# Graph attention with routed experts: moving a norm's shift to ScalarE, moving the epsilon pass on GpSimd, and two waits of GpSimd for VectorE

## The chip, the cores and the metric

The kernel runs on one core of one Trainium2 chip. The metric is the time of one execution on the device in microseconds (us). Lower is better.

## The reference

The input x is 16 graphs of 512 nodes with 128 channels; adj is 16 matrices of 512 x 512 weights, all in float32.

```python
xn = layernorm(x)
q, k, v = xn @ Wq.T, xn @ Wk.T, xn @ Wv.T            # 8 heads of 16
scores = einsum('bhqd,bhkd->bhqk', q, k) / 4 + log(adj + 1e-6)[:, None]
x = x + softmax(scores) @ v (heads joined) @ Wo.T + bo
xn = layernorm(x)
probs = softmax(xn @ router_w.T)                      # 8 experts, the best 2 of each node
x = x + sum over the 2 experts of gate * ((silu(xn @ w1.T) * (xn @ w3.T)) @ w2.T)
```

## The kernel before

There are four stages. The projections (up to about 104 us) make q, k, v. The attention stage (to about 712 us) goes graph by graph, and also does the second norm, the routing and the writing of rows by expert. The expert stage multiplies blocks of 256 rows, and the combine stage adds the two results of each node.

The change is in the attention stage. Its work is laid out in **windows**, one for each graph b, run by `every_window`: b = -1 to 18, each of 16 **slots** s. Each engine has its own `body(b, n, u, scores, maxima, tail, route, rows)` that walks the slots in order; the five flags say which parts a window has. Windows 3 to 14 have all of them. A window works on several graphs at once: the scores of graph b (`scores`), the row maxima of graph b + 1 (`maxima`), the output, the residual and the second norm of graph b - 1 (`tail`), the routing of b - 2 (`route`), and the writing of the rows of b - 3 (`rows`).

A slot is one key tile and one pair of heads:

- TensorE (PE) makes two 128 x 512 score tiles (L1058), and in the six `MASK_SLOTS` (0, 1, 4, 8, 9, 12) first adds the logarithm of adj as a matmul (L1052). It makes the scores for the maxima of the next graph (L1072). In even slots it multiplies by v the weights of slots s - 4 and s - 3 (`values`, L1018). So the products of slots 6 and 7 are used in slot 10, those of 10 and 11 in slot 14.
- ScalarE (ACT) takes the exponential of both score tiles (L796) into the ring `ex` ("weights"). The score tile of head h in slot s can be written only when the exponential of the same h in slot s - 1 is done.
- In the other ten slots adj is not added as a logarithm but multiplied: GpSimd (POOL) does it in `POOL_SLOTS` 2, 3, 6, 7, 10, 11, 14, 15 (`product`, L690), VectorE (DVE) in 5 and 13 (L967). VectorE adds the 1e-6 on its way. For GpSimd it is added ahead, in place, by one pass over the odd key tiles of adj (L714, "the epsilon pass"), in slot 5 of the window before.
- VectorE reduces the maxima of every slot (L960), and in slot 6, second half, subtracts the rounded logarithm of adj from the whole one for the next graph (`split_log`, L842, "the split").
- GpSimd also issues the eight indirect DMAs that write rows by expert (`scatter`, L700), in slots 0, 1, 4, 4, 5, 5, 8, 9.

The second norm: VectorE finishes mean and variance in slot 10 (`norm_stats`). ScalarE makes log(var + eps) in slot 11 (L735) and rstd = exp(-0.5 ...) in slot 12 (L739). VectorE makes -mean * rstd in slot 12 (`norm_shift`, L889), between the two halves of `normalise`. ScalarE applies scale and shift in slot 13 with four activations, one for each tile of nodes (`norm`, L756), and then goes on to the exponentials of slot 14. Windows 4 to 13 are a loop on each engine (two windows a turn), in which the address of x in L756 is worked out by a register instruction ahead of each activation; the other windows are written out.

All engines run their instructions in the order written, and wait for each other by semaphores only.

Of the kernel before, what the change touches and what calls it, by code (L numbers as in the profile page):

```python
# [25 lines left out]
ALU = mybir.AluOpType  # L26
ACT = mybir.ActivationFunctionType
AX = mybir.AxisListType

P = 128  # L30
# [3 lines left out]
TILES = NODES // P  # L34
# [10 lines left out]
ADJ_EPS = 1e-6  # L45
# [25 lines left out]
N_POOL, N_DVE = len(POOL_SLOTS), len(DVE_SLOTS)  # L71
# [8 lines left out]
def wait_alone(eng, m, sem, value):  # L80


    if not isinstance(value, int):
        value = eng.to_reg(value)
    if not isinstance(value, int) or value > 0:
        eng.wait_ge(m.ident_ready, 1)
        eng.wait_ge(sem, value)  # L87
# [444 lines left out]
def stage_attention(nc, ctx, m, adj_d, qk_d, rows_d, w13_d, w2_d):  # L532
# [5 lines left out]
    def sb(name, shape, dt=F32):  # L538
        return ctx.enter_context(nc.sbuf_tensor(name, shape, dt))
# [21 lines left out]
    log_var = sb("ln2_log_var", [P, TILES])  # L561
    ln_eps = sb("ln2_eps", [P, 1])
    rstd = sb("ln2_rstd", [P, TILES])
    minus_mean = sb("ln2_minus_mean_rstd", [P, TILES])
    xn = sb("xn2", [P, 2, TILES, WIDE])
    xnT = sb("xn2_T", [P, NODES])
    lmax = sb("minus_max_logit", [P, TILES])
# [113 lines left out]
    def gpsimd(pool):  # L681
        pool.memset(eps[:, :], ADJ_EPS).then_inc(eps_ready, 1)
        pool.memset(ln_eps[:, :], LN_EPS).then_inc(eps_ready, 1)
        tables.empty_rows(pool)

        def product(b, u, s):
            if s == POOL_SLOTS[0]:
                pool.wait_ge(adj_ready, b + 1)
            pool.wait_ge(exp_ready, EXPS * b + 2 * s + 2)
            pool.tensor_tensor(ex[:, s % RING, :, :], ex[:, s % RING, :, :],  # L690
                               adj[:, u, s % HALF // 2, :].unsqueeze(1).to_broadcast([P, 2, NODES]),
                               ALU.mult).then_inc(made_pool, 1)

        def scatter(c, cu, i):

            if i == 0:
                wait_alone(pool, m, marked, c + 1)
                wait_alone(pool, m, pos_ready, c + 1)
            t, k = i // TOP, i % TOP
            pool.indirect_dma_start(  # L700
                rows_d[:, :], bass.IndirectOffsetOnAxis(ap=pos2[:, cu, t, k:k + 1], axis=0),
                xn[:, cu, t, :], None).then_inc(scattered[cu], 16)

        def body(b, n, u, scores, maxima, tail, route, rows):
            v, nv = 1 - u, n + u
            for s in range(SLOTS):
                if scores and s in POOL_SLOTS:
                    product(b, u, s)
                for i, at in enumerate(SCATTER_SLOTS):
                    if rows and s == at:  # L710
                        scatter(b - 3, 1 - u, i)
                if maxima and s == 5:
                    wait_alone(pool, m, adj_loaded[v], 16 * nv + 16)
                    pool.tensor_scalar(adj[:, v, 1::2, :], adj[:, v, 1::2, :], ADJ_EPS, 1.0,  # L714
                                       ALU.add, ALU.mult).then_inc(adj_ready, 1)
        every_window(body)(pool)
        for u in (0, 1):
            pool.wait_ge(scattered[u], 16 * TILES * TOP * GRAPHS // 2)

    def scalar(act):  # L720
# [10 lines left out]
        def invert(c, k):  # L731

            if k == 0:
                act.wait_ge(mv_ready, c + 1)
                act.activation(log_var[:, :], mv[:, :, 1], ACT.Ln, bias=ln_eps[:, 0:1]  # L735
                               ).then_inc(var_read, 1)
            if k == 1:
                act.wait_ge(var_read, c + 1)
                act.activation(rstd[:, :], log_var[:, :], ACT.Exp, scale=-0.5).then_inc(rstd_ready, 1)  # L739

        def mark_rows(c, cu):
            act.wait_ge(chosen, CHOICE * c + 2)
# [9 lines left out]
        def norm(c, cn, cu):  # L752
            wait_alone(act, m, scattered[cu], 16 * TILES * TOP * cn)
            wait_alone(act, m, shift_ready, c + 1)
            for t in range(TILES):
                last = act.activation(xn[:, cu, t, 0:HID], m.x[:, c * TILES + t, :], ACT.Identity,  # L756
                                      bias=minus_mean[:, t:t + 1], scale=rstd[:, t:t + 1])
            last.then_inc(xn_ready, 1)

        def place_v(b, u):  # L760
# [22 lines left out]
        def body(b, n, u, scores, maxima, tail, route, rows):  # L783
            for s in range(SLOTS):
# [28 lines left out]
                if s == 7 and tail:  # L813
                    act.wait_ge(at_psum, b)
                    wait_pos(act, wo_psum, b - 1)
                    act.copy(anT[:, :], MISC).then_inc(at_ready, 1)
                if s == 13 and tail:
                    norm(b - 1, n - (1 - u), 1 - u)
                if s == 11 and maxima:
# [11 lines left out]
    def vector(dve):  # L831
# [43 lines left out]
        def norm_stats(c, k):  # L875
# [5 lines left out]
            if k == 1:  # L881
# [1 line left out]
                for t in range(TILES):  # L883
                    last = dve.bn_aggr(mv[:, t, :], stats[:, t, :])
                last.then_inc(mv_ready, 1)

        def norm_shift(c):
            dve.wait_ge(rstd_ready, c + 1)
            dve.scalar_tensor_tensor(minus_mean[:, :], mv[:, :, 0], -1.0, rstd[:, :],  # L889
                                     ALU.mult, ALU.mult).then_inc(shift_ready, 1)  # L890

        lg = MISC[:, 0:TILES * EXPERTS].rearrange("p (t e) -> p t e", e=EXPERTS)

# [58 lines left out]
        def body(b, n, u, scores, maxima, tail, route, rows):  # L952
            for s in range(SLOTS):

                for half in (0, 1):
# [32 lines left out]
                        pick_rows(b - 2, u, PICK_AT.index((s, half)))  # L988
                    if scores and s == 12:
                        normalise(b, 0, half)  # L990
                    if tail and s == 12 and half == 0:
                        norm_shift(b - 1)
        every_window(body)(dve)
        dve.wait_ge(pos_ready, GRAPHS)
        tables.vector(dve)
# [577 lines left out]
```

## Time and profile before

| | |
|---|---|
| median of 3 runs | 1065.41 us (1065.21 to 1069.03) |
| the profiled execution | 1064.56 us, span 1062.8 us |
| PE busy | 892.1 us (84%) |
| DVE busy | 808.3 us (76%) |
| POOL busy | 680.7 us (64%) |
| ACT busy | 561.7 us (53%) |
| mean granted TensorE clock | 0.923 |

The shares are means over four stages with different limits. The time outside the span is 1.76 us. In the profile, busy time is time in which an engine executes; idle time is given with what ended it. The granted clock is the share of TensorE's full speed that was granted, 1.00 or 0.50 at any moment.

### The profile page before, as it was taken

The numbers are of one execution on the slowest core, as the hardware profiler recorded it, in microseconds if no ns is written. First come the engines' busy times: TensorE is split into PE (matmuls) and PEld (weight loads), VectorE is DVE, ScalarE is ACT, GpSimd is POOL, SyncE is SP. The second block draws the span as 40 slices with busy tenths as digits, with TensorE's granted clock in tenths as the row PEclk, the third lists the DMA queues.
The fourth block names the chain that finished last, engine by engine and source line by source line (L and its number), as shares of the span: only waits on it lengthen the run. The fifth ranks groups of instructions, "written<-read, shape, count | busy, mean of one in ns | idle before, by whom it ended". The sixth has DMA issues, their size and how long they took to land. (4 is left out here: it accounts for less than half of the span.)

```text
span 1062.8 us, 21786 instructions
## 1 busy us (share of the span) xinstructions
PE 892.1 (84%) x5634; PEld 556.6 (52%) x5634; DVE 808.3 (76%) x1791; ACT 561.7 (53%) x1181; POOL 680.7 (64%) x479
## 2 busy tenths in 40 slices
PE   5866999999989988999899989618999999999800
PEld 3542334444444443444344434218999999999800
DVE  7968768888778778777887783247888988998746
ACT  6541646777666667675767676403333333333334
POOL 4540656687788788877887888652555555555534
PEclk9995879999999999999999999758999999999955
DMA  5985122134223331323132210036777777777367
GB/s 180 331 278 183 64 77 94 52 101 111 86 61 105 90 100 55 113 88 95 60 114 85 71 61 19 25 118 197 217 215 215 223 216 213 218 221 218 124 223 255
DMA packets 76740, 148.13 MB, mean 139 GB/s; under 512 B 17312, under 2 KB 38560, under 8 KB 74656
## 3 DMA queue, kind: packets, MB, share of 16 engines
q1 hardware_dynamic: 68000, 129.73, 40.9%
q0 software_dynamic: 8704, 17.97, 4.8%
q8 instruction: 16, 0.26, 0.1%
q14 instruction: 20, 0.16, 0.1%
HBM read 106.99 MB, written 40.13 MB: 138 GB/s over the span
## 5 line engine op out<-in xcount | busy, mean ns | idle before, releaser
L690 POOL TENSOR_TENSOR weights<-weights,adj_T 128x1024 f32<-128x1024 f32 x128 | 306.2, 2415 | 124.6 <-ACT weights L796 123.3
L796 ACT ACTIVATE weights<-psum 128x512 f32<-128x512 f32 x512 | 277.7, 595 | 185.4 <-PE psum L1058 183.9
L960 DVE TENSOR_REDUCE minus_max<-psum 128x2 f32<-128x1024 f32 x256 | 307.9, 1218 | 78.4 <-PE psum L1072 76.9
L1239 POOL DMA_INDIRECT outs_by_choice<-block_out,row_of_result x144 | 158.7, 1102 | 141.7 <-issue 61.0
L1058 PE MATMUL psum<-q_stack,k_stack 50*128 50x512 f32 x512 | 163.3, 515 | 21.3 <-ACT weights L796 19.7
L1355 PE MATMUL psum<-block_T_parts,w_parts 128*128 128x256 f32 x1296 | 175.8, 290 | 4.1 <-DVE block_T_parts L1266 2.9
L1355 PEld LDWEIGHTS psum<-block_T_parts,w_parts 128*128 128x128 f32 x1296 | 160.7, 192 | 13.4 <-DVE block_T_parts L1266 8.1
L700 POOL DMA_INDIRECT rows_by_expert<-xn,row_index x128 | 136.8, 1069 | 34.5 <-issue 31.6
L1018 PE MATMUL psum<-weights,v_pad 128*32 128x512 f32 x1024 | 141.8, 627 | 16.1 <-POOL weights L690 16.0
L1058 PEld LDWEIGHTS psum<-q_stack,k_stack 50*128 50x128 f32 x512 | 63.3, 189 | 169.6 <-ACT weights L796 114.1
L1072 PE MATMUL psum<-k_stack,q_stack 48*128 48x512 f32 x512 | 130.8, 442 | 11.7 <-DVE minus_max L960 8.8
L1052 PE MATMUL psum<-log_adj_T,four_ident 128*128 128x512 f32 x384 | 124.2, 448 | 6.4 <-ACT weights L796 5.4
L1383 ACT COPY block_T<-psum 128x256 f32<-128x256 f32 x72 | 26.8, 372 | 181.5 <-PE psum L1344 174.8
L1368 PE MATMUL psum<-weights 128*128 128x128 f32 x864 | 108.4, 275 | 0.6 <-DVE weights L1296 0.6
L1368 PEld LDWEIGHTS psum<-weights 128*128 128x128 f32 x864 | 102.1, 192 | 0.8 <-DVE weights L1296 0.7
L1052 PEld LDWEIGHTS psum<-log_adj_T,four_ident 128*128 128x128 f32 x384 | 67.3, 202 | 55.8 <-ACT weights L796 44.5
L1296 DVE TENSOR_TENSOR weights<-weights,psum 128x768 f32<-128x768 f32 x72 | 68.7, 954 | 3.1 <-ACT weights L1391 2.6
L1072 PEld LDWEIGHTS psum<-k_stack,q_stack 48*128 48x128 f32 x512 | 56.8, 199 | 18.8 <-DVE minus_max L960 12.9
L1391 ACT ACTIVATE weights<-psum 128x768 f32<-128x768 f32 x72 | 58.7, 816 | 2.0 <-PE psum L1355 2.0
L1018 PEld LDWEIGHTS psum<-weights,v_pad 128*32 128x32 f32 x1024 | 20.5, 110 | 65.1 <-issue 38.5
L1470 DVE SCALAR_TENSOR_TENSOR results_of_choices<-results_of_choices,gates 128x128 f32<-128x128 f32 x64 | 28.1, 500 | 24.2 <-ACT results_of_choices L1460 24.1
L1344 PE MATMUL psum<-ident,block_rows 128*128 128x128 f32 x144 | 28.0, 277 | 20.1 <-DMA block_rows<-rows_by_expert 20.1
(143 smaller groups left out, 1062.9 us busy)
## 6 DMA issues: line engine op xcount, KB each, us to landing
qk_parts_dram<-weights SPq DMA_DIRECT2D x16, 1024.0 KB, 5.0
adj_T<-adjT SPq DMA_DIRECT2D x16, 1024.0 KB, 5.1
w_block<-w SPq DMA_DIRECT2D x36, 384.0 KB, 3.2
weights<-w SPq DMA_DIRECT2D x72, 192.0 KB, 2.6
weights<-w SPq DMA_DIRECT2D x36, 384.0 KB, 3.4
q_stack<-qk_parts_dram SPq DMA_DIRECT2D x192, 64.0 KB, 2.2
k_stack<-qk_parts_dram SPq DMA_DIRECT2D x192, 64.0 KB, 2.2
block_rows<-rows_by_expert SPq DMA_DIRECT2D x72, 130.0 KB, 3.0
```

Source lines behind the costliest of these rows:

```text
L690: pool.tensor_tensor(ex[:, s % RING, :, :], ex[:, s % RING, :, :], adj[:, u, s % HALF // 2, :].unsqueeze(1).to_broadcast([P, 2, NODES]), A ...
L700: pool.indirect_dma_start(rows_d[:, :], bass.IndirectOffsetOnAxis(ap=pos2[:, cu, t, k:k + 1], axis=0), xn[:, cu, t, :], None).then_inc(sca ...
L796: act.activation(ex[:, s % RING, h, :], ST[h], ACT.Exp, scale=DH ** -0.5).then_inc(exp_ready, 1)
L960: dve.tensor_reduce(mx[:, 2 * (1 - u) + g, col:col + HALF + 1:HALF], SM[s % 2], AX.X, ALU.max, negate=True).then_inc(max_done, 1)
L1018: last = pe.matmul(OT[32 * head:32 * head + 32, :], vp[:, vu, t, g * GROUP + head, :], ex[:, (s + j // 2) % RING, j % 2, :], start=(t == 0 ...
L1052: pe.matmul(ST[h], ident4[:, :], mask[:, u, part, kt // 2, :], start=(part == 0), stop=False)
L1058: pe.matmul(ST[h], ks[row:row + ROWS + SHIFTS, buf, pair, kt * P:(kt + 1) * P], qs[row:row + ROWS + SHIFTS, buf, pair, :], start=not maske ...
L1072: last = pe.matmul(SM[s % 2][:, h, :], qs[row:row + ROWS, buf, pair, qt * P:(qt + 1) * P], ks[row:row + ROWS, buf, pair, :], start=True, s ...
L1239: pool.indirect_dma_start(outs_d[:, :], bass.IndirectOffsetOnAxis(ap=dest[:, q, t:t + 1], axis=0), yr[:, q, t, :], None).then_inc(y_out[q] ...
L1296: dve.tensor_tensor(hid[:, q % 2, :, :], act1[:, q % 2, :, :], H[q % 2][:, :, BLOCK:2 * BLOCK], ALU.mult).then_inc(hid_ready, 1)
L1355: last = pe.matmul(H[q % 2][:, t, a * BLOCK:(a + 1) * BLOCK], w13_parts[:, q % 2, w, c:c + P], xT_parts[:, q % 2, x, :], start=(i == 0), s ...
L1368: last = pe.matmul(Y[:, t2 * P:(t2 + 1) * P], hid[:, (q - 1) % 2, t, t2 * P:(t2 + 1) * P], w2[:, (q - 1) % DEEP, t, :], start=(t == 0), st ...
```

## The change

There are four edits.

1. `norm_shift` goes from VectorE. On ScalarE, slot 11 gets one more activation on 4 elements (minus the mean), and slot 13, right before `norm`, gets four activations on one element of each partition with a scale read from `rstd`; the last of them signals `shift_ready`.
2. The epsilon pass for graph b goes from slot 5 of window b - 1 to slot 1 of window b, after the indirect DMA of slot 1 and ahead of the product of slot 2.
3. GpSimd's product of slot 6 waits for the split of the same window (where there are maxima).
4. GpSimd's product of slot 14 waits for VectorE's product of slot 13.

```diff
@@ GpSimd
-            v, nv = 1 - u, n + u
             for s in range(SLOTS):
                 if scores and s in POOL_SLOTS:
+                    if s == 6 and maxima:
+                        pool.wait_ge(mask_ready, b + 2)
+                    if s == 14:
+                        pool.wait_ge(made_dve, N_DVE * b + N_DVE)
                     product(b, u, s)
...
-                if maxima and s == 5:
-                    wait_alone(pool, m, adj_loaded[v], 16 * nv + 16)
-                    pool.tensor_scalar(adj[:, v, 1::2, :], adj[:, v, 1::2, :], ADJ_EPS, 1.0,
+                if scores and s == 1:
+                    wait_alone(pool, m, adj_loaded[u], 16 * n + 16)
+                    pool.tensor_scalar(adj[:, u, 1::2, :], adj[:, u, 1::2, :], ADJ_EPS, 1.0,
                                        ALU.add, ALU.mult).then_inc(adj_ready, 1)
@@ ScalarE
                 act.activation(log_var[:, :], mv[:, :, 1], ACT.Ln, bias=ln_eps[:, 0:1]
                                ).then_inc(var_read, 1)
+                act.activation(minus_mean[:, 0, :], mv[:, :, 0], ACT.Copy, scale=-1.0)
...
+            if k == 2:
+                act.wait_ge(rstd_ready, c + 1)
+                for t in range(TILES):
+                    last = act.activation(minus_mean[:, 1, t:t + 1], minus_mean[:, 0, t:t + 1],
+                                          ACT.Copy, scale=rstd[:, t:t + 1])
+                last.then_inc(shift_ready, 1)
...
-                                      bias=minus_mean[:, t:t + 1], scale=rstd[:, t:t + 1])
+                                      bias=minus_mean[:, 1, t:t + 1], scale=rstd[:, t:t + 1])
...
+                if s == 13 and tail:
+                    invert(b - 1, 2)
                 if s == 13 and tail:
                     norm(b - 1, n - (1 - u), 1 - u)
@@ VectorE
-        def norm_shift(c):
-            dve.wait_ge(rstd_ready, c + 1)
-            dve.scalar_tensor_tensor(minus_mean[:, :], mv[:, :, 0], -1.0, rstd[:, :],
-                                     ALU.mult, ALU.mult).then_inc(shift_ready, 1)
...
-                    if tail and s == 12 and half == 0:
-                        norm_shift(b - 1)
```

## Rows read from the trace of the kernel before

**Rows 1.** Waits, 320 to 650 us: waiter, awaited, total us, times, longest.
```profile
PE psum L1018 <- POOL weights L690: 11.4, 9, 1.3
```

**Rows 2.** From split to split, windows 6 and 7: stretch, length, PE/PEld/DVE/ACT/POOL busy, clock, DMA.
```profile
333.89:370.56 36.67, 33.69 (x193) 14.86 (x192) 28.21 (x56) 24.23 (x53) 28.86 (x18) 0.95 0.30 88
370.56:405.73 35.17, 32.17 (x193) 14.55 (x193) 28.22 (x57) 24.29 (x53) 28.94 (x18) 1.00 0.31 90
```

**Rows 3.** Timeline, slots 6 to 10 of window 8: start, us, engine, line, [idle before].
```profile
405.73 1.22 DVE L842 TENSOR_TENSOR log_adj_T<-log_adj_whole,log_adj_T 128x1024 fp32r<-128x1024 f32 x1
406.52 1.33 POOL L714 TENSOR_SCALAR adj_T<-adj_T 128x1024 f32<-128x1024 f32 x1
407.93 4.71 POOL L690 TENSOR_TENSOR weights<-weights,adj_T 128x1024 f32<-128x1024 f32 x2
412.69 1.06 PE L1018 MATMUL psum<-weights,v_pad 128*32 128x512 f32 x8 [1.31 <-POOL weights L690]
```

**Rows 4.** Timeline, combine stage: a hand-over from VectorE to GpSimd.
```profile
1056.94 1.88 DVE L1470 SCALAR_TENSOR_TENSOR results_of_choices<-results_of_choices,gates 128x128 f32<-128x128 f32 x3
1059.00 1.26 POOL L1482 TENSOR_TENSOR result<-results_of_choices,x_all 128x512 f32<-128x512 f32 x1 [0.86 <-DVE results_of_choices L1470]
```

**Rows 5.** The epsilon pass by its line: ns min/median/max, first and last start.
```profile
L714 POOL TENSOR_SCALAR adj_T<-adj_T x16: 1046/1320/1335, 86.8 to 622.1; 128x1024 f32<-128x1024 f32 x16
```

**Rows 6.** Timeline of GpSimd, the product of slot 2 in windows 8 and 15.
```profile
395.91 2.37 POOL L690 TENSOR_TENSOR weights<-weights,adj_T 128x1024 f32<-128x1024 f32 x1 [1.15 <-ACT weights L796]
...
646.18 4.69 POOL L690 TENSOR_TENSOR weights<-weights,adj_T 128x1024 f32<-128x1024 f32 x2 [0.82 <-ACT weights L796]
```

**Rows 7.** Timeline, slots 13 to 15 of window 8, and `norm` of window 14.
```profile
418.20 1.08 ACT L796 ACTIVATE weights<-psum 128x512 f32<-128x512 f32 x2 [0.39 <-PE psum L1058]
419.23 0.63 DVE L889 SCALAR_TENSOR_TENSOR ln_minus_mean_rstd<-ln_mean_var,ln_rstd 128x4 f32<-128x4 f32 x1
420.08 1.65 ACT L756 ACTIVATE xn<-x_all,ln_minus_mean_rstd,ln_rstd 128x128 f32 x4 [0.79 <-DVE ln_minus_mean_rstd L889]
422.26 0.98 PE L1058 MATMUL psum<-q_stack,k_stack 50*128 50x512 f32 x2 [1.19 <-ACT weights L796]
...
635.54 1.65 ACT L756 ACTIVATE xn<-x_all,ln_minus_mean_rstd,ln_rstd 128x128 f32<-128x128 f32 x4 [0.66 <-DVE ln_minus_mean_rstd L889]
```

**Rows 8.** ScalarE: two lines of instructions; three copies in the chain; a timeline.
```profile
L1460 ACT ACTIVATE results_of_choices<-results_of_choices,gates x64: 384/386/402, 1018.9 to 1056.1; 128x128 f32<-128x128 f32 x64
...
L756 ACTq FUSED_REGOPS  x40: 55/58/65, 274.7 to 600.7; - x40
...
1034.25 0.97 ACT results_of_choices L1460 x3
...
685.87 0.30 ACT L735 ACTIVATE ln_log_var<-ln_mean_var,ln_eps 128x4 f32<-128x4 f32 x1 [3.50 <-DVE ln_mean_var L884]
686.19 0.20 ACT L739 ACTIVATE ln_rstd<-ln_log_var 128x4 f32<-128x4 f32 x1
686.30 0.18 ACT L750 CAST row_index<-row_float 128x8 uint32<-128x8 f32 x1
```

**Rows 9.** Timeline, `norm` of window 1.
```profile
171.03 1.65 ACT L756 ACTIVATE xn<-x_all,ln_minus_mean_rstd,ln_rstd 128x128 f32<-128x128 f32 x4 [0.18 <-DVE ln_minus_mean_rstd L889]
```

**Rows 10.** Timeline, slots 6 to 10 of window 2.
```profile
192.20 1.96 DVE L842 TENSOR_TENSOR log_adj_T<-log_adj_whole,log_adj_T 128x1024 fp32r<-128x1024 f32 x1
197.77 1.06 PE L1018 MATMUL psum<-weights,v_pad 128*32 128x512 f32 x8
```

**Rows 11.** Timeline, end of window 0; the stretches from split to split, windows 0 to 2.
```profile
133.35 3.34 DVE L967 SCALAR_TENSOR_TENSOR weights<-adj_T,weights 128x1024 f32<-128x1024 f32 x1
137.97 0.80 PE L1072 MATMUL psum<-k_stack,q_stack 48*128 48x512 f32 x2 [1.61 <-DVE minus_max L960]
...
118.54:158.22 39.68, 36.22 (x168) 14.71 (x168) 27.83 (x26) 21.70 (x42) 22.75 (x10) 0.83 0.22 68
158.22:192.20 33.98, 32.85 (x189) 15.13 (x188) 28.32 (x54) 24.64 (x52) 21.55 (x10) 1.00 0.26 81
```

More of the change, by code:

```diff
@@ L563, in stage_attention @@
     rstd = sb("ln2_rstd", [P, TILES])
-    minus_mean = sb("ln2_minus_mean_rstd", [P, TILES])
+    minus_mean = sb("ln2_minus_mean_rstd", [P, 2, TILES])
     xn = sb("xn2", [P, 2, TILES, WIDE])
```

## The prediction

> **What bounds the kernel now.** I read the table of engines first: PE is busy 84% of the span, more than any other, and the edits all lie in the attention stage. So the question is what PE waits for there. I then read the waits of the steady stretch. The one that this change can reach without doubt is PE's wait for GpSimd's product: 11.4 us in nine times, 1.3 us each [rows 1]. The reader should see that it comes once in each window, not spread out. Third, I cut the stretch 260 to 621 us at the start of each split, which gives ten pieces. Six take 36.6 to 36.7 us at a mean clock of 0.95, four take 35.2 us at 1.00; one of each is shown [rows 2]. VectorE, ScalarE and GpSimd have the same busy time in both kinds, so the 1.5 us are TensorE's: a short stretch at half its speed. Fourth, the timelines of single windows, which tell what is late where.
>
> In slots 5 to 10 GpSimd works without a gap: its scatters done, it takes the epsilon pass from 406.52 to 407.85 and the products of slots 6 and 7 to 407.93 + 4.71 = 412.64; PE, idle for 1.31, starts at 412.69 [rows 3]. So the epsilon pass stands on the path that sets the window. The second stop of PE is in slot 15, 1.19 us behind the exponential of slot 14, which stands behind `norm` on ScalarE, which stood 0.79 us idle for VectorE's shift [rows 7].
>
> **The change, part by part.** The sum is made for the profiled execution, 1064.56 us; that is 0.85 below the median, 1065.41, and I leave the difference in the range.
>
> *The epsilon pass leaves slot 5, and the product of slot 6 waits for the split.* Windows 3 to 14, twelve of them. Without the pass GpSimd could go on at 406.52. The split ends at 405.73 + 1.22 = 406.95. The hand-over from VectorE to GpSimd is the gap from 1056.94 + 1.88 = 1058.82 to 1059.00, 0.18 us [rows 4]. The product of slot 6 then starts at 407.13 and not at 407.93: 0.80 us earlier. PE's idle time falls from 1.31 to 0.51, and everything behind it is fed by PE or by GpSimd, so it all moves with it: 12 x 0.80 = 9.6 us less. Bounds: nothing, if another engine takes over the wait; 1.31 x 12 = 15.7, if PE's whole idle time went. I keep 9.6, since all three times are read in one window. The wait itself costs little here: the split has begun 0.7 us before GpSimd is free. Behind it on GpSimd stand both products and the scatters of slots 8 and 9, and PE's `values` of slots 10 and 14 wait for them; all of them come 0.80 earlier than now.
>
> *The epsilon pass in slot 1.* By its line it takes 1.05 at least and 1.32 in the middle [rows 5]; the 1.32 are in slot 5, where it starts while the split still runs [rows 3]. In slot 1 the room is GpSimd's idle time ahead of the product of slot 2: 1.15 us in window 8, whose predecessor lost nothing to the clock, more in the others; 0.82 in window 15 [rows 6]. With 0.07 to start, 1.12 fits. If it took 1.32 it would push slot 2 by 0.24, and this would be taken up by the time that GpSimd now waits for the split, 407.13 - 406.52 = 0.61. So nothing in windows 3 to 14. Window 15 has no split to wait for and no pass today: 1.12 + 0.05 - 0.82 = +0.35 us.
> VectorE's instructions at that time reduce from PSUM. The Trainium skill (SBUF — State Buffer, "Who interferes with whom") says that a VectorE instruction contends with GpSimd's reads only when it has two SBUF inputs; by that rule the pass takes its 1.05 in slot 1. The sum is the same with 1.32.
>
> *The shift on ScalarE.* VectorE loses L889, and nothing waits for VectorE there: its maxima of slots 12 to 15 are waited for a slot later. On ScalarE, `norm` now follows its own four small activations. Their cost is not in the trace; the nearest row is the activation with a scale from SBUF on 128 elements, 0.386 us, three of which take 0.97, so each next one starts (0.97 - 0.386) / 2 = 0.29 later [rows 8]. Bounds per window for the time from the end of slot 13's exponentials to `norm`. Above: four of these at full size, started 0.10 before the exponential's end as 686.30 is before 686.19 + 0.20 = 686.39, plus 0.03 for a wait on ScalarE's own result (686.17 to 686.19): -0.10 + 3 x 0.29 + 0.39 + 0.03 = 1.19. Below: activations on 4 elements without a scale from SBUF, 0.20 long and 0.11 apart: -0.10 + 0.33 + 0.20 + 0.03 = 0.46. I take 0.77, near the middle, since one element is short like the lower and the scale is like the upper. Today it is 0.66 in window 14, and 0.79 in the loop, window 8 [rows 7]; the 0.13 more are the register instruction ahead of L756 [rows 8] and its start, and they come on top of my sum too, since the wait for the shift stays in front of it. So windows 3 to 14 each get 0.11 longer, 12 x 0.11 = +1.3 (0.46 gives -0.20 each, 1.19 gives +0.53). In windows 1 and 2 VectorE had no GpSimd product beside it and `norm` starts after 0.18 [rows 9]; PE's stop of slot 15 hangs on it there as in window 8, so +0.59 each. Window 15 is much like them, +0.4. Together +2.9. The copy in slot 11 lies in the 0.4 us that ScalarE waits for PE ahead of slot 12: nothing; without that cover 0.2 a window.
> The Trainium skill (ScalarE: Activation LUTs, "What ACT_TABLE_LOAD costs") gives 186 ns for an activation with constants, some 93 ns more for each operand read from SBUF and 93 ns of overlap; an estimate by it is 0.28 for each, 0.19 apart, and 0.78 in all, and the sum would be the same.
>
> *The waits in windows 0 to 2.* There GpSimd gets to its product of slot 6 first, and the split takes 1.96 and not 1.22 [rows 10]. With the wait the products of window 2 end at 192.20 + 1.22 + 0.18 + 4.72 = 198.3, and PE, which has never stopped, wants them at 197.77: +0.6; window 1 by the same sum +0.1; window 0 nothing. The wait of slot 14 finds VectorE's product done in all windows but 0: it ends before the exponential of slot 14, about 0.3 us in window 8. In window 0 the product takes 3.34 instead of 1.22 beside GpSimd, and PE stands 1.61 us for the maximum behind it; from that point on the clock is at half speed for a while: the mean from this split to the next is 0.83, and 1.00 one window later [rows 11]. The wait puts VectorE first: -1.6. If the clock then holds, PE gains more. The one stretch is 39.68 us and the other 33.98, 5.70 apart, of which 1.6 are the stop: up to 4.1 for the clock. Whether it holds no row tells; I take half, 2.05, and keep 0 and 4.1.
>
> *The clock in the steady part.* Six falls of 1.5 us each. The stop ahead of them, at slot 15, gets 0.1 longer by my sum, and the length of a window shifts where it lies; I leave six: 0. Between none and twelve it would be -9 to +9.
>
> **The sum.** -9.6 + 0.35 + 2.9 + 0.7 - 1.6 - 2.05 = -9.3 us, and 1064.56 - 9.3 = 1055.3.
>
> **The rivals.**
> *A. The falls go too.* ScalarE's stop before `norm` was 0.66 us in window 14, and no fall followed; each of the six falls stands behind a stop of 0.77 to 0.79, as in window 8 [rows 7]. If the four activations bring the stop to 0.66 in the loop too, few falls are left: -9.0, and (0.90 - 0.66) x 12 = 2.9 for the shorter stop: 1043.4. Against it: a stop of 0.79 had no fall behind it in windows 7, 9, 11 and 13 either, so the stop is not all of it.
> *B. The path moves over.* PE's idle time at slot 10 is taken over by ScalarE's or VectorE's chain, so the 9.6 don't come: 1064.9. For it: PE also stops for ScalarE in slots 5 to 7 and 15. Against: at slot 10 both had been waiting for PE.
> *C. More stop on ScalarE.* With 1.19 for the four activations: +0.42 x 15 = 6.3, so 1061.6. With a fall in all twelve windows instead: 1064.3.
> *D. The other side: the four activations don't overlap.* Each scale is read from SBUF, and if each waited for the last one to finish, it would be 4 x 0.386 + 0.03 = 1.57, 0.80 more than my 0.77, in fifteen windows: +12, and 1067.3. It decides from about 0.6 more on, where 9.3 us are used up. Against it: the three of row L1460 overlap.
> *E. The edits do nothing measurable:* GpSimd's pass is hidden wherever it stands. PE's 1.31 behind GpSimd speak against it; 1064.
>
> **How the numbers follow.** The forecast, 1050 to 1059.5, has 0.52; A 0.12; B and E 0.10; C 0.19; D 0.07. The range goes from near A to just before D and takes in most of C, with B at its edge: 1045 to 1064.5. 0.5% is 5.3 us, about what a measurement tells from no change; the borders are 1060.1 and 1070.7. Faster: forecast, A and half of C, 0.73. Same: B, E, the rest of C and most of D, 0.23. Slower: the rest of D, with falls besides, 0.04.
>
> **What would show it.** In the profile after: the product of slot 6 starts 0.2 us behind the split's end, and PE's idle time before `values` of slot 10 is about 0.5 us; the epsilon pass takes 1.05 us in slot 1 and the product of slot 2 waits for ScalarE as before; the split takes 1.2 us in every window; `norm` starts 0.8 to 0.9 us behind slot 13's exponentials; VectorE's product of window 0 takes 1.2 us, PE has no stop behind it; windows of 34.5 us at full clock and 36.0 with a fall, about six of these. I am wrong if the small activations take over 1 us together, if another engine ends PE's wait at slot 10, or if the number of falls is far from six.

## The result: slower by 0.7%

The changed kernel takes 1076.95 us (median of 9 runs, 1064.08 to 1080.81), the kernel before 1066.64 (9 runs, 1063.48 to 1069.63). The ratio is 1.0073, 95% interval 1.0044 to 1.0102; it leaves out the slowest of the nine runs of the changed kernel, and the two medians alone are 0.97% apart. The forecast was 1055.3 us with a range of 1045.0 to 1064.5: wrong in sign and outside its range. One of the nine runs of the changed kernel took 1064.08 us, with a mean granted clock of 0.911; the other eight have 0.894 to 0.905.

The profiled execution took 1077.16 us, span 1075.0 us. First the head of its page, to compare with the table of before; the last line is the clock's row of the kernel before.

```profile
span 1075.0 us, 21871 instructions
PE 913.4 (85%) x5634; PEld 569.0 (53%) x5634; DVE 796.5 (74%) x1775; ACT 575.5 (54%) x1261; POOL 670.4 (62%) x479
PEclk9985899999999888988988899757999999999955
...
PEclk9995879999999999999999999758999999999955
```

VectorE and GpSimd got less busy, as they should. TensorE has the same 5634 matmuls and is 21 us busier. That points to its speed, and the row of the granted clock has eights in the steady part where before had nines.

The second view is the stretch from split to split, which answers to [rows 2] and [rows 11]: stretch, length, PE/PEld/DVE/ACT/POOL busy, clock, DMA. The first row is window 0 to 1, then 3 to 4, then windows 5 to 6, 9 to 10 and 10 to 11.

```profile
120.68:153.63 32.95, 30.66 (x168) 12.57 (x168) 24.07 (x27) 21.70 (x42) 19.90 (x9) 1.00 0.28 81
223.86:258.18 34.32, 31.54 (x191) 14.06 (x190) 27.77 (x55) 24.64 (x57) 28.38 (x18) 1.00 0.33 92
...
293.53:332.66 39.13, 37.30 (x207) 17.48 (x204) 28.05 (x56) 26.62 (x60) 27.87 (x17) 0.91 0.29 80
444.89:482.40 37.51, 35.13 (x193) 15.83 (x192) 27.85 (x55) 25.14 (x58) 28.54 (x18) 0.91 0.31 84
482.40:519.95 37.55, 35.24 (x193) 15.87 (x193) 27.85 (x55) 25.17 (x58) 28.59 (x18) 0.91 0.30 86
```

A window at full clock takes 34.32 us (from 3 to 4, the last without a fall), 0.85 less than the 35.17 of before: the edits did what they were meant to do, and a little more. But from window 5 on there is no such window left. The stretch from 5 to 6 takes 39.13 us and each of the eight behind it 37.3 to 37.6, at a clock of 0.91, where before six of ten had 36.7 at 0.95 and four 35.2 at 1.00. The next rows, a stretch before, in and after one fall of the clock, show what the 0.91 is made of. The last row is a fall in the kernel before:

```profile
424.00:461.07 37.07, 34.72 (x192) 15.59 (x192) 27.42 (x55) 24.87 (x57) 28.36 (x17) 0.91 0.32 86
461.07:467.90 6.83, 6.83 (x24) 3.10 (x23) 2.90 (x3) 2.88 (x6) 6.16 (x4) 0.51 0.37 93
467.90:498.60 30.70, 28.37 (x173) 12.75 (x169) 24.98 (x52) 22.31 (x52) 22.38 (x14) 1.00 0.28 83
...
424.26:427.67 3.41, 3.41 (x16) 1.11 (x14) 1.45 (x2) 1.40 (x3) 3.26 (x3) 0.50 0.46 132
```

The clock is at its lower level, 1.2 GHz and not 2.4, for 6.8 us in a window. Before, a fall lasted 3.4 us. It costs 37.51 - 34.32 = 3.2 us, where a fall of before cost 1.5. It comes behind the stop of slot 15 in eight windows in a row, 6 to 13, 37.5 us apart. Window 5 has a short one there, and a long one behind another stop: a load of adj came late, ScalarE stood 1.75 us for it and TensorE 2.07 us for ScalarE, and the fall starts 0.2 us behind.

```profile
288.64 1.15 ACT L781 ACTIVATE log_adj_T<-adj_T,adj_eps 128x1024 fp32r<-128x1024 f32 x1 [1.75 <-DMA adj_T<-adjT]
290.32 1.28 PE L1064 MATMUL psum<-q_stack,k_stack 50*128 50x512 f32 x2 [2.07 <-ACT weights L807]
...
290.48:297.31 6.83, 6.83 (x24) 3.13 (x24) 5.11 (x6) 4.25 (x10) 4.46 (x4) 0.50 0.20 60
```

The ledger, in length of stretches, after minus before: up to the first split +1.5, window -1 to 0 +0.6, 0 to 1 -6.7, 1 to 2 +1.9 (a short fall at 171 us that before did not have), 2 to 3 +1.2, 3 to 4 -0.7, 4 to 5 -1.4, 5 to 6 +2.4, the eight stretches from window 6 to 14 +12.6, the rest +0.9. Together +12.3, and the spans differ by 1075.0 - 1062.8 = 12.2.

Now the stop ahead of slot 15, in window 9, which answers to [rows 7]. The timeline gives start, us, engine, line and [idle before]; L748 are the four small activations, L767 is `norm`, L1064 the scores, L1154 the transposes of the norm's output.

```profile
457.72 0.66 ACT L748 ACTIVATE ln_minus_mean_rstd<-ln_minus_mean_rstd,ln_rstd 128x1 f32<-128x1 f32 x3
458.36 1.06 PE L1024 MATMUL psum<-weights,v_pad 128*32 128x512 f32 x8
458.59 1.65 ACT L767 ACTIVATE xn<-x_all,ln_minus_mean_rstd,ln_rstd 128x128 f32 x4 [0.21 <-ACT ln_minus_mean_rstd L748]
460.77 1.27 PE L1064 MATMUL psum<-q_stack,k_stack 50*128 50x512 f32 x2 [1.35 <-ACT weights L807]
462.40 1.11 PE L1154 MATMUL psum<-ident,xn 128*128 128x128 f32 x4
```

TensorE stands for 1.35 us, and before it stood for 1.19. The fall of the clock starts at 461.1, 0.4 us after the end of this stop; in window 8 of before it started at 424.3, 2.0 us after the stop.

The stop at slot 10, which answers to [rows 3]: the split, GpSimd with its wait for it, then TensorE.

```profile
444.89 1.21 DVE L855 TENSOR_TENSOR log_adj_T<-log_adj_whole,log_adj_T 128x1024 fp32r<-128x1024 f32 x1
446.27 2.38 POOL L690 TENSOR_TENSOR weights<-weights,adj_T 128x1024 f32<-128x1024 f32 x1 [0.66 <-DVE log_adj_T L855]
...
451.03 1.06 PE L1024 MATMUL psum<-weights,v_pad 128*32 128x512 f32 x8 [0.50 <-POOL weights L690]
```

The epsilon pass and the four activations by their lines, and the products of window 0 on VectorE with the split before it, which answer to [rows 5], [rows 8] and [rows 11]:

```profile
L718 POOL TENSOR_SCALAR adj_T<-adj_T x16: 1043/1045/1057, 88.6 to 656.1; 128x1024 f32<-128x1024 f32 x16
...
L748 ACT ACTIVATE ln_minus_mean_rstd<-ln_minus_mean_rstd,ln_rstd x64: 279/288/296, 166.2 to 700.7; 128x1 f32<-128x1 f32 x64
...
120.68 1.22 DVE L855 TENSOR_TENSOR log_adj_T<-log_adj_whole,log_adj_T 128x1024 fp32r<-128x1024 f32 x1
...
135.51 1.22 DVE L975 SCALAR_TENSOR_TENSOR weights<-adj_T,weights 128x1024 f32<-128x1024 f32 x1
```

So the profile already says where the time is. It leaves open why the falls grew: by the longer stop (theory 1), by the shorter window, which puts every stop where a fall follows (theory 2), or by something else. In the same traces the stop of slot 10 speaks against length alone: TensorE stood there for 0.9 to 1.3 us in the loop's windows of before, and no fall followed it.

### The profile page after: what moved, and what is told of

It is laid out like the page before. It is cut to its first block and busy times, and to the rows that moved or that the text cites. A ratio compares the mean times of both kernels' runs of the same rounds, so it can differ in the third digit from the quotient of the medians.

```text
span 1075.0 us, 21871 instructions
## 1 busy us (share of the span) xinstructions
PE 913.4 (85%) x5634; PEld 569.0 (53%) x5634; DVE 796.5 (74%) x1775; ACT 575.5 (54%) x1261; POOL 670.4 (62%) x479
## 5 line engine op out<-in xcount | busy, mean ns | idle before, releaser
L690 POOL TENSOR_TENSOR weights<-weights,adj_T 128x1024 f32<-128x1024 f32 x128 | 301.6, 2378 | 142.7 <-ACT weights L807 113.3
L1064 PE MATMUL psum<-q_stack,k_stack 50*128 50x512 f32 x512 | 166.1, 523 | 26.4 <-ACT weights L807 26.4
L700 POOL DMA_INDIRECT rows_by_expert<-xn,row_index x128 | 135.3, 1057 | 37.5 <-issue 31.5
L1064 PEld LDWEIGHTS psum<-q_stack,k_stack 50*128 50x128 f32 x512 | 64.2, 191 | 174.6 <-ACT weights L807 128.7
L1024 PE MATMUL psum<-weights,v_pad 128*32 128x512 f32 x1024 | 146.7, 647 | 6.6 <-POOL weights L690 6.6
L1078 PE MATMUL psum<-k_stack,q_stack 48*128 48x512 f32 x512 | 134.3, 451 | 9.0 <-DVE minus_max L968 7.9
L1058 PE MATMUL psum<-log_adj_T,four_ident 128*128 128x512 f32 x384 | 127.6, 458 | 6.8 <-ACT weights L807 5.8
L1058 PEld LDWEIGHTS psum<-log_adj_T,four_ident 128*128 128x128 f32 x384 | 69.6, 209 | 60.9 <-ACT weights L807 43.0
L1476 DVE SCALAR_TENSOR_TENSOR results_of_choices<-results_of_choices,gates 128x128 f32<-128x128 f32 x64 | 24.4, 441 | 28.0 <-ACT results_of_choices L1466 28.0
```

The lines of the kernel that those rows point to most:

```text
L700: pool.indirect_dma_start(rows_d[:, :], bass.IndirectOffsetOnAxis(ap=pos2[:, cu, t, k:k + 1], axis=0), xn[:, cu, t, :], None).then_inc(sca ...
L1024: last = pe.matmul(OT[32 * head:32 * head + 32, :], vp[:, vu, t, g * GROUP + head, :], ex[:, (s + j // 2) % RING, j % 2, :], start=(t == 0 ...
L1058: pe.matmul(ST[h], ident4[:, :], mask[:, u, part, kt // 2, :], start=(part == 0), stop=False)
L1064: pe.matmul(ST[h], ks[row:row + ROWS + SHIFTS, buf, pair, kt * P:(kt + 1) * P], qs[row:row + ROWS + SHIFTS, buf, pair, :], start=not maske ...
L1078: last = pe.matmul(SM[s % 2][:, h, :], qs[row:row + ROWS, buf, pair, qt * P:(qt + 1) * P], ks[row:row + ROWS, buf, pair, :], start=True, s ...
```

## The experiments

Falls are counted between the splits of windows 4 and 14, in the one profiled execution of each kernel; its time is not always near the median. A full window is a stretch from split to split without a fall. "Stop" is TensorE's idle time ahead of slot 15 in the loop's windows.

| kernel | median us | ratio to before, 95% | full window | stop | falls: short (3.4 us), long (6.8 us) |
|---|---|---|---|---|---|
| before | 1066.64 | 1 | 35.2 | 1.16-1.19 | 6, 0 |
| changed | 1076.95 | 1.0073 (1.0044-1.0102) | 34.3 | 1.33-1.35 | 1, 9 |
| e1 edits 2, 3, 4 | 1052.70 | 0.9879 (0.9838-0.9921) | 34.3 | 1.13-1.18 | 7, 1 |
| e2 edit 1 | 1073.97 | 1.0086 (1.0064-1.0109) | 35.3 | 1.33-1.35 | 7, 0 |
| e3 edit 4 | 1060.68 | 0.9946 (0.9927-0.9965) | 35.2 | 1.16-1.19 | 4, 2 |
| e4 edits 2, 3 | 1054.64 | 0.9876 (0.985-0.9903) | 34.5 | 1.12-1.17 | 8, 0 |
| e5 changed, filled | 1046.52 | 0.9826 (0.9796-0.9856) | 34.5 | 0.2 | 1, 0 |
| e6 e1, filled | 1042.32 | 0.9797 (0.9768-0.9826) | 34.3 | 0.26 | 1, 0 |
| e7 e1, 2 copies | 1057.47 | 0.994 (0.9904-0.9977) | 34.4 | 1.22-1.27 | 6, 0 |
| e8 before, filled | 1053.64 | 0.9899 (0.9869-0.9929) | 35.2 | 0 | 0, 0 |
| e9 e1, 4 copies | 1075.25 | 1.0089 (1.0049-1.013) | none | 1.42-1.45 | 2, 7 |
| e10 changed, small ones in slot 12 | 1040.77 | 0.978 (0.9731-0.983) | 33.75 | 0.3 | 2, 1 |
| e11 e10, filled | 1034.72 | 0.9733 (0.9685-0.9781) | 33.7 | 0 | 0, 0 |

The stop is that of most windows. Where the shift is on VectorE, one or two windows of e1, e4 and e7 and the first five of e9 had a stop some 0.5 us shorter: there VectorE's shift did not fall beside a product of GpSimd, and took 0.10 us and not 0.6 (e1). e1 to e4, e5 to e8, and e9 to e11 ran together, each group on one chip beside runs of the kernel before, so a ratio says more than a difference of medians across groups.

Not every fall stands behind the stop of slot 15. As in window 5 of the changed kernel, some follow a stop of TensorE in the middle of a window, of 0.7 to 1.5 us, where ScalarE had waited 0.4 to 1.2 us for a late load of adj: one fall of e1, one of e2, one of the long ones of e3, the only ones of e5 and e6, two of e7, all three of e10. The late loads come in other windows in each execution, and not each is followed by a fall: one with a stop of 1.85 us in e4 has none.

**e1, the shift on VectorE again.** The changed kernel without edit 1:

```diff
-                if s == 13 and tail:
-                    invert(b - 1, 2)
...
+                    if tail and s == 12 and half == 0:
+                        norm_shift(b - 1)
```

> The changed kernel with edit 1 undone: the shift is made by VectorE in slot 12 again, the epsilon pass in slot 1 and both waits stay. Theory 1 (the longer stop of TensorE ahead of slot 15, 1.35 against 1.18 us, is what turned six falls of the clock of 3.4 us into nine of 6.8): the stop goes back to about 1.2, windows 4 to 13 take 34.2 us at full clock, falls are short (3.4) and at most six: 1050 to 1057 us. Theory 2 (the shorter window of edits 2 and 3 puts every stop where a fall follows, whatever made the shift): falls in nearly every window here too, 1066 us or more.

1052.7 us, 1.2% faster than before, as theory 1 had it. The stop is back at 1.15 us and the falls are short but for one. There are more of them than theory 1 said, seven and one long against six. The last stretches of its profile:

```profile
503.32:539.15 35.83, 33.65 (x193) 14.86 (x193) 28.19 (x57) 24.25 (x53) 28.57 (x18) 0.95 0.30 88
539.15:574.99 35.84, 33.66 (x193) 15.59 (x193) 28.28 (x56) 24.36 (x53) 28.57 (x18) 0.95 0.31 90
574.99:610.86 35.87, 33.77 (x193) 14.96 (x193) 28.19 (x56) 24.26 (x53) 28.50 (x18) 0.95 0.30 88
```

Each has one short fall, 1.5 us over the 34.3 of a full window. So both theories have a part: in the shorter window nearly every stop has a fall behind it (theory 2), and it is with edit 1 on top that they are long in window after window (theory 1). Edit 1 costs 24 us on top of the other three by the medians, 21 by the ratios.

**e2, edit 1 alone** on the kernel before:

```diff
+                if s == 13 and tail:
+                    invert(b - 1, 2)
...
-                    if tail and s == 12 and half == 0:
-                        norm_shift(b - 1)
```

> The kernel before with edit 1 alone: the shift on ScalarE, the rest as before. Theory 1: the stop is 1.35 us, falls of 6.8 us come in most windows although the epsilon pass is still in slot 5: 35.3 us at full clock and about 38 with a fall, 1080 us or more. Theory 2: about six short falls as before, plus 0.15 us in each of twelve windows and 0.6 in three: 1068 to 1070 us.

1073.97 us, 0.9% slower. The stop is 1.34 us, but the falls are short; there are three more of them in windows 1 to 3 (at 171, 205 and 243 us), where before had none. Neither expectation was met: theory 1 as I wrote it, length alone, wanted long falls here. Two stretches, with a fall and without:

```profile
370.86:407.72 36.86, 33.70 (x193) 14.82 (x192) 27.84 (x55) 25.06 (x58) 28.88 (x18) 0.95 0.29 86
407.72:443.07 35.35, 31.59 (x191) 14.07 (x191) 27.86 (x55) 24.69 (x57) 28.93 (x18) 1.00 0.30 90
```

The four edits don't add up: e1 gives 1.2% less, e2 0.9% more, and together they give 0.7% more and not 0.3% less. A long fall in window after window came only where the long stop and the short window were there at once, in the changed kernel and in e9. Single long falls came without: two in e3, which has the stop and the window of before, one in e1 and one in e10.

**e3, edit 4 alone** (the kernel before with the wait of slot 14):

```diff
+                    if s == 14:
+                        pool.wait_ge(made_dve, N_DVE * b + N_DVE)
```

> The kernel before with edit 4 alone: the product of slot 14 waits for VectorE's product of slot 13. Forecast's step: window 0 loses the stop of 1.6 us and, if the clock holds there, 4.1 us or more besides; from there on the windows are those of before. Both theories: 5.7 to 6.7 us less than before, 1059 us, unless the falls of the windows 4 to 13 come at other places, since all of them start earlier: each fall more or less is 1.5 us.

1060.68 us, 0.5% less than before. Window 0 to 1 is 32.91 us and not 39.68, and the half-speed stretch there is gone. But this comparison of two executions gives the edit too much. In e2 and e8 window 0 is still that of the kernel before, with the product of 3.34 us and a stop of 1.63 and 1.65 us behind it, and the clock held at 1.00: the stretch takes 34.97 us. So the wait by itself gives 34.97 - 32.91 = 2.1 us, and the other 4.7 are a half-speed stretch of 13.7 us that followed the stop in the profiled execution of before; in e4 it was 3.4 us, in e2 and e8 nothing. One line, with VectorE's product at full speed and the maxima right behind it, which answers to the 3.34 us of [rows 11]:

```profile
133.64 1.22 DVE L970 SCALAR_TENSOR_TENSOR weights<-adj_T,weights 128x1024 f32<-128x1024 f32 x1
```

and the stop and the stretch in e8, without the wait:

```profile
138.51 0.49 PE L1072 MATMUL psum<-k_stack,q_stack 48*128 48x512 f32 x2 [1.65 <-DVE minus_max L960]
...
118.88:153.85 34.97, 31.00 (x170) 12.68 (x168) 27.99 (x26) 21.86 (x42) 22.87 (x10) 1.00 0.25 77
```

**e4, edits 2 and 3 alone** (the epsilon pass in slot 1, the wait of slot 6):

```diff
+                    if s == 6 and maxima:
+                        pool.wait_ge(mask_ready, b + 2)
...
-                if maxima and s == 5:
+                if scores and s == 1:
```

> The kernel before with edits 2 and 3 alone: the epsilon pass in slot 1 and the product of slot 6 waiting for the split; the shift stays on VectorE. Windows at full clock take 34.2 to 34.4 us and not 35.17. Theory 1: short falls, at most as many as before: 9 us less, 1056 us. Theory 2: a fall in nearly every window: about the time of before or more, 1064 to 1070 us. Window 0 keeps its half-speed stretch.

1054.64 us, with eight short falls, one in each of the last eight windows, which take 35.8 to 35.9 us. Theory 1's time, with theory 2's number of falls. Window 0 has a fall of 3.4 us behind its stop.

**e5, the stop filled.** The changed kernel, with four matmuls in slot 14 whose result nobody reads; they go to the scratch bank of PSUM between two uses of it:

```diff
+                if s == 14 and scores and tail:
+                    pe.wait_ge(an_ready, 2 * b + 1)
+                    for _ in range(4):
+                        pe.matmul(MISC, ident4[:, :], mask[:, u, 0, 0, :], start=True, stop=True)
```

> The changed kernel with four matmuls of 128 x 512 into the unused scratch bank of PSUM in slot 14, behind its values and behind VectorE's normalise, so that TensorE has work during its stop ahead of slot 15; they feed nothing. Theory 1 (falls follow the stop in which TensorE has nothing to do): the falls of windows 1 to 14 are gone, windows take 34.3 to 34.5 us, 1043 to 1048 us. Rival (the falls have another cause, or are set by the number of matmuls): falls stay, and the four matmuls only add work: 1077 us or more.

1046.52 us, 30 us less than the changed kernel by the medians and 26 by the ratios, though it does more. The timeline of TensorE shows the four matmuls (L1150) and what is left of the stop; the stretches behind it stay at full clock:

```profile
477.07 1.06 PE L1024 MATMUL psum<-weights,v_pad 128*32 128x512 f32 x8
478.07 1.20 PE L1150 MATMUL psum<-log_adj_T,four_ident 128*128 128x512 f32 x4
479.49 0.98 PE L1064 MATMUL psum<-q_stack,k_stack 50*128 50x512 f32 x2 [0.23 <-ACT weights L807]
...
463.60:498.15 34.55, 32.90 (x196) 14.89 (x195) 27.84 (x56) 24.79 (x58) 28.53 (x18) 1.00 0.30 92
498.15:532.68 34.53, 33.60 (x199) 15.49 (x198) 27.84 (x56) 25.47 (x58) 28.48 (x18) 1.00 0.31 92
```

ScalarE's part is untouched: slot 15 starts when the exponential of slot 14 is done, as in the changed kernel. All that changed is that TensorE has work in the meantime. This shows the cause: the falls behind this stop follow from TensorE having nothing to do in it. The one short fall that is left, at 424.9 us, stands behind another stop, of 1.02 us, where ScalarE had waited for adj.

**e6, the same on e1** (three matmuls, shift on VectorE).

```diff
+                    for _ in range(3):
+                        pe.matmul(MISC, ident4[:, :], mask[:, u, 0, 0, :], start=True, stop=True)
```

> The kernel of e1 (shift on VectorE, other edits in place) with three such matmuls in slot 14. Theory 1: no falls in windows 1 to 14, windows of 34.2 us: ten or more short falls of 1.5 us saved from e1, 1036 to 1041 us. Rival: 1053 us as e1, or more.

1042.32 us, a little above the range expected. Without falls behind this stop the price of edit 1 is 1046.5 - 1042.3 = 4.2 us by the medians, whose intervals overlap, and 3.1 by the windows of the two profiled executions; with falls it is 24. The forecast had 2.9.

**e7, the stop made longer by something else.** e1 with two copies into a scratch tile ahead of `norm`:

```diff
             wait_alone(act, m, shift_ready, c + 1)
+            for k in (0, 1):
+                act.activation(pad[:, k, :], mv[:, :, 0], ACT.Copy, scale=-1.0)
```

> The kernel of e1 with two copies of four elements on ScalarE into a scratch tile between the wait for the shift and norm: the stop is as long as in the changed kernel (1.33 us and not 1.15), but the shift is made by VectorE. Theory 1, by the length of the stop alone: falls of 6.8 us in most windows, 1070 to 1078 us. Rival (the activations with a scale from SBUF, or the missing VectorE instruction, matter by themselves): 0.2 us in each of fifteen windows, 1056 us.

1057.47 us, ten runs from 1050.6 to 1065.1: between the two expectations, near the rival's. The copies made the stop 1.25 us, not the 1.33 I had wanted. The falls of the profiled execution are short, but it took 1051.0 us, and says nothing of the four runs above 1061. By itself this settled nothing.

**e8, the kernel before, filled** with four matmuls as in e5:

> The kernel before with four such matmuls in slot 14. Theory 1: the six falls of 1.5 us between 260 and 621 us are gone and all windows take 35.2 us: 9 us less than before, 1056 us; window 0 keeps its half-speed stretch. Rival: 1066 us or more.

1053.64 us. All windows take 35.2 us:

```profile
432.43:467.63 35.20, 33.67 (x199) 15.49 (x198) 28.25 (x56) 24.64 (x54) 28.94 (x18) 1.00 0.32 91
467.63:502.80 35.17, 32.44 (x192) 14.43 (x191) 28.20 (x57) 23.61 (x52) 28.93 (x18) 1.00 0.32 91
```

The six falls of the kernel before had been in it all along for 9 us, and have the same cause. The stop of slot 10 is still there, 0.8 to 1.3 us in the loop's windows, and has no fall behind it. One part of the expectation was wrong: window 0 has no half-speed stretch, though nothing was changed ahead of window 1 (see e3).

**e9, four copies and not two**, with the shift on VectorE:

```diff
-            for k in (0, 1):
+            for k in (0, 1, 2, 3):
```

> The kernel of e1 with four copies of four elements and not two ahead of norm. e1 had a stop of 1.15 us and a median of 1052.7, e7 with two copies 1.23 and 1057.5. Theory 1 (length of the stop): 1.35 to 1.4 us as in the changed kernel or above it, falls of 6.8 us in most windows, 1070 us or more. Rival (the small activations with a scale from SBUF matter by themselves): 1060 us, 0.2 us more in fifteen windows than e7.

1075.25 us, ratio 1.0089, the time of the changed kernel without its edit 1. The stop is 1.45 us, and long falls come in seven windows in a row:

```profile
459.98 1.27 PE L1065 MATMUL psum<-q_stack,k_stack 50*128 50x512 f32 x2 [1.45 <-ACT weights L803]
...
460.20:467.00 6.80, 6.80 (x24) 3.10 (x23) 3.29 (x3) 2.97 (x6) 6.06 (x4) 0.50 0.31 90
...
481.53:519.07 37.54, 35.10 (x193) 15.82 (x192) 28.30 (x57) 24.76 (x57) 28.57 (x18) 0.91 0.28 85
```

Two copies of four elements more cost 18 us over e7 by the medians and 16 by the ratios; all four cost 23 over e1. So in the short window it is the length of this stop that counts, and not the kind of activation that makes it: 1.15 us gives 1052.7, 1.25 gives 1057.5, 1.45 gives 1075.3.

**e10, the small activations a slot earlier.** The changed kernel, with the last step of the shift on ScalarE behind rstd in slot 12:

```diff
-                if s == 13 and tail:
-                    invert(b - 1, 2)
...
+                if s == 12 and tail:
+                    invert(b - 1, 2)
```

> The changed kernel with its four small activations in slot 12, behind rstd and the row numbers, and not in slot 13 ahead of norm. The shift stays on ScalarE. Theory 1: norm starts 0.2 us behind slot 13's exponentials and the stop ahead of slot 15 is 0.6 us as in windows 1 and 2 of before, so no falls follow; slot 13's exponentials come 0.4 to 0.5 us later, since ScalarE had only 0.39 us of room there: windows of 33.9 to 34.3 us, 1040 to 1046 us. Rival (the shift on ScalarE costs wherever it stands): falls as in the changed kernel, 1070 us or more.

1040.77 us, 2.2% faster than before and 36 us faster than the changed kernel (31 by the ratios), by moving four activations. ScalarE's chain shows why: `norm` (L767) follows slot 13's exponentials at once, and TensorE's stop is 0.30 us, half of what was expected; so the windows are a little shorter than expected too.

```profile
503.69 0.85 ACT L748 ACTIVATE ln_minus_mean_rstd<-ln_minus_mean_rstd,ln_rstd 128x1 f32<-128x1 f32 x4
504.44 1.05 ACT L807 ACTIVATE weights<-psum 128x512 f32<-128x512 f32 x2
505.40 1.64 ACT L767 ACTIVATE xn<-x_all,ln_minus_mean_rstd,ln_rstd 128x128 f32 x4
...
507.57 0.98 PE L1064 MATMUL psum<-q_stack,k_stack 50*128 50x512 f32 x2 [0.30 <-ACT weights L807]
...
492.46:526.21 33.75, 32.39 (x195) 14.59 (x194) 27.76 (x55) 25.08 (x58) 28.45 (x18) 1.00 0.31 94
```

**e11, e10 filled** with two matmuls in slot 14:

> The kernel of e10 with two matmuls into the scratch bank in slot 14. Theory 1: nothing is left for them to prevent: within 2 us of e10. If e10 still has falls, it is faster by 1.5 us or more for each of them.

1034.72 us, 2.7% faster than before, with no fall from window 0 to 14. It has the lowest median of all, but the intervals of e10 and e11 overlap. The expectation said that e11 would be faster if e10 still had falls, and e10 had two short ones and a long one; but that is not shown to be the work of the two matmuls. All three falls of e10 stand in the middle of a window, 16 us or more behind slot 15, after a stop of 0.7 to 1.2 us that followed a late load of adj and that e11 does nothing about. In the profiled execution of e11 the waits for such loads were under 0.5 us. The long fall of e10:

```profile
588.66 1.15 ACT L781 ACTIVATE log_adj_T<-adj_T,adj_eps 128x1024 fp32r<-128x1024 f32 x1 [0.80 <-DMA adj_T<-adjT]
590.35 0.98 PE L1064 MATMUL psum<-q_stack,k_stack 50*128 50x512 f32 x2 [1.12 <-ACT weights L807]
...
592.44:599.27 6.83, 6.83 (x28) 3.39 (x24) 4.88 (x6) 3.90 (x10) 5.95 (x4) 0.50 0.06 21
```

## Why the prediction was wrong, step by step

**The epsilon pass and the wait of slot 6: right.** The product of slot 6 starts 446.27 - 446.10 = 0.17 us behind the split's end (forecast 0.18), TensorE's idle time at slot 10 is 0.50 (0.51), the pass takes 1.045 us in slot 1 (1.05), a full window 34.3 us (34.5). e4 alone is 1.2% faster. Rival B is out. The pass took 1.04 to 1.06 us in all sixteen windows, so the trace agrees with the rule that the prediction took from the Trainium skill (SBUF — State Buffer, "Who interferes with whom"). The prediction told it too narrowly: the Trainium skill names VectorE's two-port modes there besides two SBUF inputs, which no run here shows.

**The shift on ScalarE: right in size.** `norm` starts 0.94 us behind slot 13's exponentials (0.90 for the loop), 0.82 to 0.84 in the windows written out (0.77). The activations take 0.29 us each and start 0.19 apart. Rival D is out. An estimate by the Trainium skill (ScalarE: Activation LUTs, "What ACT_TABLE_LOAD costs") is 0.28 and 0.19; the trace agrees. The direct cost of edit 1 was 3.1 to 4.2 us by e5 and e6, and the sum had 2.9.

**The waits in windows 0 to 2: right for the waits, open for the clock.** The stretch from window 0 to 1 is 6.7 us shorter, and the sum had 1.6 + 2.05. The wait gives 2.1 of it by e2 and e8. The 2.05 for the clock was half of what could be lost, taken because no row told; the other 4.7 us are a half-speed stretch that followed the stop in one execution, and in others, of kernels not changed up to there, did not. In the windows behind, e1 gives 0.04 and 0.52 us for the wait of slot 6, where the sum had 0.1 and 0.6.

**The clock in the steady part: this step failed.** The prediction wrote: "Six falls of 1.5 us each. The stop ahead of them, at slot 15, gets 0.1 longer by my sum, and the length of a window shifts where it lies; I leave six: 0. Between none and twelve it would be -9 to +9." Three things in it were wrong. The number: nine long falls and a short one, and not six; eight of the long ones behind the stop of slot 15. The cost of one: 3.2 us and not 1.5, since a fall can be twice as long; no window of before showed one in the steady part, and the bound of +9 rested on the 1.5. And the independence: the sum priced the 0.16 us that the stop got longer at 0.1 us a window, and left the falls where they were, though rival A had said that they hang on this very stop. e5 shows that they do. By the mechanism of A the other direction stood open just as well, a longer stop with more falls; rival C had it with the short fall's price, at most 1064.3. With the measured 3.2 us in nine windows in place of 1.5 in six, the sum is 1055.3 + 28.8 + 1.5 - 9.0 = 1076.6, and the profiled execution took 1077.2. That it comes so near is in part luck, as the errors of the small terms cancel in it: window 0 gave 3.1 us more than forecast, and the other windows from -1 to 3, one of them with a short fall, took about as much more. One of the nine long falls is owed to the late load of adj in window 5, which no term of the sum had.

**The part that the shorter window plays** is the other half. e1 and e4 have the stop of the kernel before, yet eight falls and not six. The gain of 0.8 us a window is paid back in part by this, which no step of the prediction had; they are still 1.2% faster. The counts are of one execution each, and one fall in each of e1 and e3 is owed to a late load of adj.

The Trainium skill (TensorE: Matmul & The Clock Gate, "What's actually happening") says that a monitor sets the clock by how busy the engine has been of late. e5 and e8 agree: with the idle time of this stop filled and nothing else changed, the falls behind it go.

**Long or short.** One regularity holds in all the traces, for the falls behind the stop of slot 15 in windows 1 to 14. The 17 long ones (8 of the changed kernel, 7 of e9, one each of e1 and e3) start between the end of the stop and 0.43 us after it; the 42 short ones start 0.45 to 2.3 us after it. In e2, which has the long stop but only short falls, none starts earlier than 0.58. So where a fall starts against the stop goes with its length, and a longer stop is not enough for a long fall; in the shorter window the long stop came with an early start again and again. This is read from the traces, and no experiment moved the start alone. It doesn't hold for the other stops: the long fall of e10 starts 2.1 us after its own.

Left open: why a given stop is followed by a fall at all, and why that of slot 10, as long as that of slot 15, never was. Nor was it tried whether a start of the windows at another moment would lift the changed kernel out of its pattern, as its one run of 1064 us suggests.

## What to carry to other kernels

A stop of TensorE has two prices: its length, and the half-speed stretch that may follow it. If the clock of the kernel before falls behind a certain stop, read every edit for what it does to that stop, both ways, and put the falls of the forecast in as a range with a price that is not that of the shortest fall. Where a stop can't be removed, a few matmuls into unused PSUM space in it are a cheap test, and here a gain in themselves: 1.0% for the kernel before (e8), 30 us for the changed one (e5). And a stretch at half speed seen in one execution is no fixed cost: look for it in a second one before it goes into a sum.

## What the hardware showed that I had not expected

- 0.3 us more of idle time in each of some fifteen windows cost 22.6 us (e9 against e1): five times its own length.
- Falls fall into step with the loop: eight windows of 37.3 to 37.6 us in a row, each with a long fall 37.5 us after the last, where the kernel before changed between 36.7 and 35.2 us.
- A stop of 0.9 to 1.3 us at slot 10 had no fall behind it in any of ten windows of the kernel before, while six of ten stops of 1.16 to 1.19 us at slot 15 had one.
- The same stop in window 0 was followed by 13.7, 3.4 or 0 us at half speed (before, e4, e2 and e8).
- Edits 2 to 4, with -1.2% (e1), and edit 1, with +0.9% (e2), gave +0.7% together: their effects on the clock don't add.
- A matmul that computes nothing makes the kernel faster: 60 matmuls of 0.3 us saved 30 us of 1077 (e5).
